# The last output rows of two attentions completed by halves, one quantised input row moved between inner rows, and 9 fillers in place of 19

## The chip, the cores and the metric

The kernel runs on one core of a Trainium2 chip. Time is device microseconds (us) of that core. Below, PE is TensorE, DVE is VectorE, ACT is ScalarE, POOL is GpSimd, and SP is the engine whose queue starts nearly all DMAs. P is 128 partitions, RT = 4 row tiles of 128 tokens make up the 512 tokens, and D = 512 is the width of the model.

## The reference

Six residual steps, each on a layer norm of `x` (2 x 256 x 512, float32). The change touches the end of step 4, the whole of step 3 and the end of step 5.

```python
x = x + _L0_attn_ref(_layernorm(x))            # autocorrelation by FFT, top delays
x = x + _L0_xattn_ref(_layernorm(x), ctx, ...) # quantised product with the context
x = x + _L0_ffn_ref(_layernorm(x), w_gate, w_up, w_down)
x = x + _L1_attn_ref(...)                      # 32 query heads, 8 key heads, head 128
x = x + _L1_xattn_ref(...)                     # 16 query heads, 4 key heads, head 96
x = x + _L1_ffn_ref(...)                       # 8 experts, top 2

# _L0_ffn_ref: every operand quantised in blocks of 32 along the contraction
gate, up = _mx_linear(x, w_gate), _mx_linear(x, w_up)   # fp6 of x, fp4 of w, 512 -> 1376
inter = silu(gate) * up
return _mx_linear(inter, w_down)                        # fp6 of inter, 1376 -> 512

# _L1_attn_ref, _L1_xattn_ref: softmax(q k^T / sqrt(hd)) v, heads joined, @ wo.T
```

## The kernel before, in words

Every engine has its own instruction stream, written out by hand; the engines meet at counting semaphores (`s["..."]`), and each waits in program order. No scheduler or planner moves anything, so an engine that waits holds up all that stands behind it in its stream.

**The feed-forward part** (step 3). For each of 4 row tiles r, DVE first quantises the layer-normed row `H[:, r]` into `HQ[:, r]` (`quantised_row`: the three instructions L1251, L1256, L1263). PE transposes it into PSUM bank 6 or 7 (`ffn_input`, L1712), ACT copies it out (`quantised_out`, L828). PE then makes `gate(r)` in banks 0 to 2 and `up(r)` in banks 3 to 5 (`half_products`, L1750), ACT takes Silu of the gate (`gate_tanh`, L852). What is called inner row r is the next stretch on DVE: gate times up (L1392), a block maximum (L1150), three small instructions, and the quantising triple L1255, L1256, L1263, which ends in `IQ`. PE transposes `IQ` in two parts through bank 6 (`inner_transposed`, L1772; ACT copies them out, L858), and makes `down(r)` in bank 7: the residual row through an identity (L1778) and 11 products (L1781). ACT writes bank 7 back to `X` (`down_out`, L880), and DVE takes the statistics of that row for the next layer norm (`down_stats`, L1127). In this stage PE works ahead: `gate(r+2)` stands behind the first part of `inner_transposed(r)`, and `up(r+2)` behind its second part. Before the last inner row, PE transposes the finished rows 0 and 1 of the next layer norm (L1623), ACT copies them (L886), and PE makes the new values of the next attention from them (`new_values1`, L1797). On POOL, `weight_lo` (L658) subtracts the rounded part of a query weight tile as soon as ACT has written that part (L735).

**The end of an attention** (`attention` on PE, ACT and DVE, used for steps 4 and 5). The last of the heads' groups ends with the output projection of four heads for each row tile r into bank `LAST_BANKS[r]` (`project_out`). Every product of the two attentions is three matmuls (`product`, L1834 to L1836): high by high, high by low, low by high. The values of the last head come only now (`last_head_values`), in two halves of 256 tokens, half 0 for rows 0 and 1, half 1 for rows 2 and 3. Of each half ACT copies the high part out of PSUM (L1015) and DVE the low part (L1513). Between the end of its last unit and these two copies ACT has other work, `prepare`: the rounded parts of the next step's weights (L1029 in the first attention, L1057 in the second). In the second attention DVE has a `prepare` too (L1560). Then DVE adds each finished output row to `X` (`output_added`, L1456) and takes its statistics (`row_stats`, L1127, with two aggregations L1131 and the variance L1133 after every second row). The layer norm follows: POOL's power (L626), DVE's `H` rows (L1122), and PE's transposes of them (L1623). Ahead of these transposes PE runs `keep_running(19)`, 19 products of the identity with itself (L1616) that nobody reads; they are called fillers below, and the trace has two matmul records for each.

## Time and profile before

| | before |
|---|---|
| median of 3 runs | 1201.78 us (1201.77 to 1203.25) |
| the profiled execution | 1202.33 us, its span 1200.1 us |
| mean granted TensorE clock | 0.976 |
| PE busy | 1114.4 us, 93% of the span |
| DVE, ACT, POOL busy | 875.7, 604.9, 489.7 us |
| chain that ended last | PE 77%, DVE 12%, ACT 4%, issue 3%, POOL 2%, DMA 1% |

The trace is of one execution, so its times are held against its own 1202.33 us; the span leaves 2.2 us of it outside. In the timelines a row begins with the start of a group of instructions and its length, and ends in brackets with the idle time of that engine before it and what ended it. A granted clock of 1.00 is 2.4 GHz, 0.50 is 1.2 GHz. The feed-forward part runs from about 174 to 241 us, the first attention ends at about 808 us, the second at about 1100 us.

### The profile page before, as it was taken

What the parts mean: (1) busy time and instruction counts of PE and PEld (TensorE: products, weight loads), DVE (VectorE), ACT (ScalarE), POOL (GpSimd) and SP (SyncE); (2) the same over time, 40 slices, a digit from 0 to 9 for tenths busy, and PEclk for the clock granted to TensorE, in tenths of its full rate; (3) what the DMA queues carried; (4) which work ended last, traced back from release to release, by engine and by line L of the source; (5) the groups of instructions that cost most, each with busy time, mean ns of one, the idle gap of its engine ahead of it and who ended that gap; (6) DMA issues with size and microseconds to landing.
All of it is one profiled execution on the core that took longest, in us unless ns stands there. A gap on an engine that the chain in (4) does not pass through costs nothing.

```text
span 1200.1 us, 17819 instructions
## 1 busy us (share of the span) xinstructions
PE 1114.4 (93%) x5934; PEld 891.7 (74%) x5934; DVE 875.7 (73%) x1480; ACT 604.9 (50%) x1231; POOL 489.7 (41%) x360
## 2 busy tenths in 40 slices
PE   3977867898999999999999999999899999989998
PEld 2433333377888888888888888787888889888887
DVE  6999988769868777787868777647676676655444
ACT  2523443345656656565646565543665655552110
POOL 2370000124655545464646555452656565550000
PEclk9788988899999999999999999999999999999999
DMA  8364144220010011111010100141103020211231
GB/s 322 125 220 140 53 154 165 76 84 18 19 58 27 23 52 31 52 31 44 26 57 17 41 16 14 62 140 34 54 19 91 18 86 4 50 55 48 70 105 70
DMA packets 41813, 83.12 MB, mean 69 GB/s; under 512 B 10211, under 2 KB 18916, under 8 KB 38564
## 3 DMA queue, kind: packets, MB, share of 16 engines
q1 hardware_dynamic: 40164, 77.24, 19.7%
q0 software_dynamic: 1600, 5.24, 1.4%
q8 instruction: 29, 0.48, 0.2%
q14 instruction: 20, 0.16, 0.0%
HBM read 71.59 MB, written 10.22 MB: 68 GB/s over the span
## 4 chain that ended last, share of the span: by engine, by line
PE 77%; DVE 12%; ACT 4%; issue 3%; POOL 2%; DMA 1%; SPq 0%; ACTq 0%; DVEq 0%; POOLq 0%
PE PS L1834 21%; PE PS L1836 20%; PE PS L1835 20%; PE PS L1965 9%; PE PS L1797 1%; PE PS L1641 1%; ACT arena L951 1%; PE PS L1623 1%; PE PS L1781 1%; ACT PTH L966 1%; DVE arena L1263 1%; PE PS L1692 1%; PE PS L1808 1%; DMA arena<-in_ctx 1%; PE PS L1750 1%
## 5 line engine op out<-in xcount | busy, mean ns | idle before, releaser
L673 POOL TENSOR_TENSOR arena<-arena,rsum 128x768 f32<-128x768 f32 x192 | 283.3, 1476 | 371.7 <-DVE rsum L1434 371.7
L966 ACT ACTIVATE PTH<-PS 128x384 fp32r<-128x384 f32 x384 | 168.0, 490 | 252.4 <-PE PS L1965 251.9
L1429 DVE TENSOR_REDUCE nmax<-PS 128x1 f32<-128x768 f32 x192 | 183.0, 953 | 117.2 <-PE PS L1836 116.1
L1479 DVE TENSOR_TENSOR PTL<-PS,PTH 128x384 fp32r<-128x384 f32 x384 | 194.5, 547 | 7.9 <-ACT PTH L966 7.2
L951 ACT ACTIVATE arena<-PS,nmax 128x768 f32<-128x768 f32 x192 | 174.2, 908 | 40.3 <-DVE nmax L1429 40.2
L1965 PE MATMUL PS<-identf,arena 128*128 128x128 f32 x1152 | 158.7, 273 | 7.4 <-DVE PTL L1479 3.7
L1965 PEld LDWEIGHTS PS<-identf,arena 128*128 128x128 f32 x1152 | 130.2, 140 | 11.0 <-POOL arena L673 5.5
L1834 PE MATMUL PS<-PTH,VSH 128*128 128x512 f32 (+1 forms) x198 | 81.0, 409 | 2.4 <-DVE OTL L1450 2.0
L658 POOL TENSOR_TENSOR WQL<-arena,WQH 128x512 fp32r<-128x512 f32 x44 | 57.2, 1302 | 60.2 <-ACT WQH L735 60.2
L1836 PE MATMUL PS<-PTH,VSL 128*128 128x512 f32 (+1 forms) x198 | 76.4, 386 | 0.0
L1834 PE MATMUL PS<-WOH,OTH 128*128 128x512 f32 (+1 forms) x180 | 74.2, 412 | 2.1 <-DVE OTL L1450 2.0
L1834 PE MATMUL PS<-HTH,WQH 128*128 128x512 f32 x176 | 73.6, 418 | 2.8 <-issue 2.8
L1835 PE MATMUL PS<-PTL,VSH 128*128 128x512 f32 (+1 forms) x198 | 76.0, 384 | 0.0
L1434 DVE RECIPROCAL rsum<-psum_exp 128x1 f32<-128x1 f32 x192 | 31.5, 164 | 58.9 <-ACT arena L951 51.5
L1835 PE MATMUL PS<-WOL,OTH 128*128 128x512 f32 (+1 forms) x180 | 71.0, 394 | 0.0
L1836 PE MATMUL PS<-WOH,OTL 128*128 128x512 f32 (+1 forms) x180 | 70.8, 394 | 0.0
L658 POOL TENSOR_TENSOR WOL<-arena,WOH 128x512 fp32r<-128x512 f32 (+1 forms) x48 | 69.8, 1454 | 0.0
L1836 PE MATMUL PS<-HTH,WQL 128*128 128x512 f32 x176 | 69.6, 396 | 0.0
L1835 PE MATMUL PS<-HTL,WQH 128*128 128x512 f32 x176 | 69.5, 395 | 0.0
L1444 DVE TENSOR_TENSOR QTL<-arena,QTH 128x512 fp32r<-128x512 f32 x37 | 62.3, 1685 | 9.6 <-ACT QTH L943 9.6
L1834 PE MATMUL PS<-PTH,VH 128*96 128x256 f32 x192 | 57.0, 297 | 3.5 <-DVE OTL L1450 3.5
L1836 PE MATMUL PS<-PTH,VL 128*96 128x256 f32 x192 | 54.5, 284 | 0.0
(274 smaller groups left out, 2559.2 us busy)
## 6 DMA issues: line engine op xcount, KB each, us to landing
arena<-in_wo SPq DMA_DIRECT2D x12, 1024.0 KB, 4.8
arena<-in_wq SPq DMA_DIRECT2D x44, 256.0 KB, 2.6
arena<-in_expert_w SPq DMA_DIRECT2D x8, 1024.0 KB, 4.8
arena<-in_wgu SPq DMA_DIRECT2D x11, 512.0 KB, 4.4
arena<-v_dram SPq DMA_DIRECT2D x8, 384.0 KB, 3.4
arena<-in_wd SPq DMA_DIRECT2D x4, 704.0 KB, 4.7
arena<-in_ctx SPq DMA_DIRECT2D x4, 512.0 KB, 3.5
arena<-in_ctx_t SPq DMA_DIRECT2D x2, 1024.0 KB, 10.7
```

Of the source, the lines that this page charges most:

```text
L658: pool.tensor_tensor(fr(lo), raw, hi, ALU.subtract).then_inc(s["w_ready"], heads)
L673: pool.tensor_tensor(PR[:, u % 4, :], PR[:, u % 4, :], rsum[:, u % 4:u % 4 + 1].broadcast_to([P, KEYS]), ALU.mult).then_inc(s["pn_ready"], 1)
L951: act.activation(PR[:, slot, :], SC[pair][:, 0:KEYS], ACT.Exp, bias=nmax[:, slot:slot + 1], accum_out=psum_exp[:, slot:slot + 1]).then_inc ...
L966: act.activation(fr(PTH[:, (u // 4) % 2, 3 * half:3 * half + 3, u % 4 * P:(u % 4 + 1) * P]), bank(B_PT[half])[:, 0:3 * P].rearrange("p (k ...
L1429: dve.tensor_reduce(nmax[:, slot:slot + 1], SC[pair][:, 0:KEYS], AX.X, ALU.max, negate=True)\
L1434: dve.reciprocal(rsum[:, slot:slot + 1], psum_exp[:, slot:slot + 1]).then_inc(s["rsum_ready"], 1)
L1444: dve.tensor_tensor(fr(QTL[:, j, :]), QT[:, j, :], QTH[:, j, :], ALU.subtract)\
L1479: dve.tensor_tensor(fr(PTL[:, (u // 4) % 2, ks, cols]), bank(B_PT[half])[:, 0:3 * P].rearrange("p (k c) -> p k c", k=3), PTH[:, (u // 4) % ...
L1834: pe.matmul(out, fr(xh), fr(yh), start=start, stop=False)
L1835: pe.matmul(out, fr(xh), fr(yl), start=False, stop=False)
L1836: return pe.matmul(out, fr(xl), fr(yh), start=False, stop=stop)
L1965: mm = pe.transpose(bank(B_PT[half])[:, k * P:(k + 1) * P], PR[:, u % 4, c * P:(c + 1) * P], identf[:])
```

## The change

Three things, in four streams.

**Feed-forward part.** Input row 3 is no longer quantised ahead of inner row 0: its three DVE instructions stand behind inner row 1, where `down_stats(0)` stood, and `down_stats(0)` moves behind inner row 2. On PE, `gate(1)` stands between the transposes of input rows 1 and 2, and the transpose of row 3 behind the first part of `inner_transposed(1)`, in bank 7, which `down` uses too, so it waits for `down_used`. ACT's copy of it stands between its copy for that part and the Silu of gate 3.

**Ends of both attentions.** PE projects heads 0 to 2 of rows 0 and 1, makes half 0 of the last head's values, projects heads 0 to 2 of row 2, completes rows 0 and 1, makes half 1, and completes rows 2 and 3. On DVE the additions and statistics of rows 0 and 1 stand ahead of the copy of half 1. The matmuls are the same ones, in another order.

**Fillers.** `keep_running(9)` in place of `keep_running(19)` ahead of the transposes behind each attention.

```diff
@@ ACT, feed-forward part
-            for r in range(1, RT):
-                if r == RT - 1:
-                    gate_tanh(1)
-                quantised_out(r, 6 + r % 2, "hqt_psum", "hqt_ready")
+            quantised_out(1, 7, "hqt_psum", "hqt_ready")
+            gate_tanh(1)
+            quantised_out(2, 6, "hqt_psum", "hqt_ready")
...
                 inner_transposed(r, 0)
+                if r == 1:
+                    quantised_out(3, 7, "hqt_psum", "hqt_ready")
                 if r + 2 < RT:
                     gate_tanh(r + 2)
@@ DVE, feed-forward part
-            for r in range(1, RT):
+            def ffn_input(r):
                 of_row = slice(nb * (r - 1), nb * r)
...
+            for r in range(1, RT - 1):
+                ffn_input(r)
...
-                if r:
-                    down_stats(r - 1)
+                if r == 1:
+                    ffn_input(RT - 1)
+                elif r == 2:
+                    down_stats(0)
+                    down_stats(1)
+                elif r == 3:
+                    down_stats(2)
@@ DVE, end of an attention
-                for r in range(RT):
-                    output_added(first + groups - 1, r, LAST_BANKS[r])
...
+                    for r in range(half * RT // 2, (half + 1) * RT // 2):
+                        output_added(first + groups - 1, r, LAST_BANKS[r])
...
@@ PE, feed-forward part
-                if r >= 2:
-                    pe.wait_ge(s["hqt_ready"], r - 1)
+                if r == 2:
+                    pe.wait_ge(s["hqt_ready"], 1)
+                elif r == 3:
+                    pe.wait_ge(s["down_used"], 1)
...
-            for r in range(1, RT):
-                if r == RT - 1:
-                    gate(1)
-                ffn_input(r)
+            ffn_input(1)
+            gate(1)
+            ffn_input(2)
             up(1)
...
                 inner_transposed(r, 0)
+                if r == 1:
+                    ffn_input(3)
                 if r + 2 < RT:
                     gate(r + 2)
@@ PE, end of an attention
-                for r in range(RT):
+                for r in range(2):
                     project_out(g, r, LAST_BANKS[r], range(GH - 1), last=True)
-                last_head_values(g)
+                last_head_values(g, 0)
+                project_out(g, 2, LAST_BANKS[2], range(GH - 1), last=True)
                 pe.wait_ge(s["ot_half_ev"], 2 if first else 1)
-                for r in range(RT):
-                    if r == RT // 2:
-                        pe.wait_ge(s["ot_ev"], GH * (g + 1))
+                for r in range(2):
                     project_out(g, r, LAST_BANKS[r], range(GH - 1, GH), last=True)
+                last_head_values(g, 1)
+                project_out(g, 3, LAST_BANKS[3], range(2), last=True)
+                pe.wait_ge(s["ot_ev"], GH * (g + 1))
+                project_out(g, 2, LAST_BANKS[2], range(GH - 1, GH), last=True)
+                project_out(g, 3, LAST_BANKS[3], range(2, GH), last=True)
...
-            keep_running(19)
+            keep_running(9)
             transposed(2)
```

On DVE in the feed-forward part, this is how the streams stand, before first; L1251 to L1263 on `H` is an input row, L1392 the start of an inner row, L1263 with 128x1408 its end.

```order
L1251 TENSOR_TENSOR H<-H,arena 128x512 [waits hq_ready]
L1256 TENSOR_SCALAR arena<-H 128x512 [waits dve_chain]
L1263 TENSOR_TENSOR arena<-arena 128x512 [waits dve_chain]
L1392 TENSOR_TENSOR arena<-arena,PS 128x1408 [waits up_psum,tanh_ready,hq_ready]
...
L1263 TENSOR_TENSOR arena<-arena,blkscale 128x1408 [waits iqt_psum,dve_chain]
L1127 BN_STATS stats<-X 128x6 [waits down_used]
L1392 TENSOR_TENSOR arena<-arena,PS 128x1408 [waits up_psum,tanh_ready]
```

Here are the same places of DVE's stream after the change.

```order
L1264 TENSOR_TENSOR arena<-arena,blkscale 128x1408 [waits iqt_psum,dve_chain]
L1252 TENSOR_TENSOR H<-H,arena 128x512
L1257 TENSOR_SCALAR arena<-H 128x512 [waits dve_chain]
L1264 TENSOR_TENSOR arena<-arena 128x512 [waits dve_chain]
L1396 TENSOR_TENSOR arena<-arena,PS 128x1408 [waits up_psum,tanh_ready,hq_ready]
...
L1128 BN_STATS stats<-X 128x6 [waits down_used] x2
```

The input row of three instructions has left the place ahead of the first inner row and stands between inner rows 1 and 2; the statistics that waited there for `down_used` stand one inner row later.

On DVE at the end of the first attention, before: OTL is the low part of the last head's half, L1456 the addition of an output row.

```order
L1513 TENSOR_TENSOR OTL<-PS,OTH 128x256 [waits ot_half_hi]
L1513 TENSOR_TENSOR OTL<-PS,OTH 128x256 [waits ot_hi]
L1456 TENSOR_TENSOR X<-X,PS 128x512 [waits y_psum]
L1127 BN_STATS stats<-X 128x6 [waits y_added]
L1456 TENSOR_TENSOR X<-X,PS 128x512 [waits y_psum]
```

And after the change, at the same place of DVE's stream:

```order
L1522 TENSOR_TENSOR OTL<-PS,OTH 128x256 [waits ot_half_hi]
L1465 TENSOR_TENSOR X<-X,PS 128x512 [waits y_psum]
L1128 BN_STATS stats<-X 128x6 [waits y_added]
...
L1134 TENSOR_SCALAR var_eps<-mean_var 128x2 [waits dve_chain]
L1522 TENSOR_TENSOR OTL<-PS,OTH 128x256 [waits ot_hi]
L1465 TENSOR_TENSOR X<-X,PS 128x512 [waits y_psum]
```

Two additions, two statistics, the aggregation and the variance now stand between the copies of the two halves.

On PE in inner row 1 of the feed-forward part, after the change (L1783 transposes `IQ`, L1721 the input row, L1761 is gate or up):

```order
L1783 MATMUL PS<-identb,arena 128x128 [waits iqt_ready,iq_ready]
L1783 MATMUL PS<-identb,arena 128x128 x7
L1721 MATMUL PS<-identb,arena 128x128 [waits down_used,hq_ready]
L1721 MATMUL PS<-identb,arena 128x128 x3
L1761 MATMUL PS<-arena 128x512 [waits tanh_ready,hqt_ready]
L1761 MATMUL PS<-arena 128x512 x7
```

Before, `gate(3)` followed the first two of these rows directly; now the input row's transposes stand between, with a wait for DVE and one for ACT's copy of bank 7.

## Rows read from the trace of the kernel before

**Rows 1.** Timeline of DVE in the feed-forward part: start, length, group, idle before.
```profile
181.74 0.69 DVE L1251 TENSOR_TENSOR H<-H,arena 128x512 f32<-128x512 f32 x1
...
184.03 1.62 DVE L1392 TENSOR_TENSOR arena<-arena,PS 128x1408 f32<-128x1408 f32 x1
...
189.36 1.63 DVE L1255 TENSOR_TENSOR arena<-arena,blkinv 128x1408 f32<-128x1408 f32 x1
...
205.54 0.70 DVE L1127 BATCH_NORM_STATS2 stats<-X 128x6 f32<-128x512 f32 x1 [2.50 <-ACT X L880]
206.15 1.60 DVE L1392 TENSOR_TENSOR arena<-arena,PS 128x1408 f32<-128x1408 f32 x1
...
211.49 2.26 DVE L1255 TENSOR_TENSOR arena<-arena,blkinv 128x1408 f32<-128x1408 f32 x1
```

**Rows 2.** Timeline of PE in the feed-forward part.
```profile
175.47 6.24 PE L1750 MATMUL PS<-arena 128*128 128x512 bf16 x24 [0.69 <-ACT arena L828]
...
193.72 1.01 PE L1772 MATMUL PS<-identb,arena 128*128 128x128 bf16 x8 [5.46 <-DVE arena L1263]
...
205.16 2.54 PE L1750 MATMUL PS<-arena 128*128 128x512 bf16 x12
...
216.40 1.04 PE L1772 MATMUL PS<-identb,arena 128*128 128x128 bf16 x8 [2.80 <-DVE arena L1263]
...
225.97 7.13 PE L1797 MATMUL PS<-arena,HT 128*128 128x512 f32 x16 [0.97 <-ACT HT L886]
```

**Rows 3.** Timeline of POOL in the feed-forward part.
```profile
202.40 1.76 POOL L658 TENSOR_TENSOR WQL<-arena,WQH 128x512 fp32r<-128x512 f32 x1 [32.91 <-ACT WQH L735]
211.00 1.27 POOL L658 TENSOR_TENSOR WQL<-arena,WQH 128x512 fp32r<-128x512 f32 x1 [6.84 <-ACT WQH L735]
```

**Rows 4.** Stretches of 3 us: busy time (instructions) of PE, PEld, DVE, ACT, POOL; granted clock; DMA.
```profile
122.00:125.00 3.00, 1.87 (x3) 0.97 (x4) 3.00 (x4) 1.07 (x4) 0.00 (x0) 0.76 0.00 0
...
216.00:219.00 3.00, 1.49 (x12) 1.23 (x13) 2.90 (x7) 1.02 (x1) 0.70 (x1) 0.50 0.93 285
219.00:222.00 3.00, 3.00 (x7) 0.95 (x7) 3.00 (x3) 2.90 (x4) 0.00 (x0) 0.50 0.17 64
222.00:225.00 3.00, 3.00 (x17) 1.66 (x15) 2.86 (x5) 0.29 (x2) 1.27 (x1) 0.91 0.00 0
...
288.00:291.00 3.00, 1.66 (x9) 1.28 (x8) 2.95 (x3) 1.14 (x3) 3.00 (x2) 1.00 0.00 0
```

**Rows 5.** Timeline of PE at the end of the first attention.
```profile
787.70 0.47 PE L1834 MATMUL PS<-WOH,OTH 128*128 128x512 f32 x1
...
796.09 0.28 PE L1834 MATMUL PS<-PTH,VSH 128*128 128x256 f32 x1
...
803.17 4.40 PE L1616 MATMUL PS<-identf 128*128 128x128 f32 x38
808.25 2.25 PE L1623 MATMUL PS<-identf,H 128*128 128x128 f32 x16 [0.68 <-DVE H L1122]
```

**Rows 6.** Timeline of DVE there.
```profile
801.01 0.42 DVE L1513 TENSOR_TENSOR OTL<-PS,OTH 128x256 fp32r<-128x256 f32 x1 [1.74 <-ACT OTH L1015]
801.35 0.68 DVE L1456 TENSOR_TENSOR X<-X,PS 128x512 f32<-128x512 f32 x1
802.07 0.69 DVE L1127 BATCH_NORM_STATS2 stats<-X 128x6 f32<-128x512 f32 x1
...
806.57 0.69 DVE L1127 BATCH_NORM_STATS2 stats<-X 128x6 f32<-128x512 f32 x1
```

**Rows 7.** Timeline of ACT there.
```profile
793.46 1.49 ACT L1029 ACTIVATE WK2H<-arena 128x1536 fp32r<-128x1536 f32 x1 [3.82 <-DMA arena<-in_wk]
```

**Rows 8.** Timelines of DVE and PE at the end of the second attention.
```profile
1086.16 2.29 DVE L1560 TENSOR_TENSOR EXWL<-arena,EXWH 128x2048 fp32r<-128x2048 f32 x1 [0.18 <-ACT EXWH L1057]
...
1079.46 0.47 PE L1834 MATMUL PS<-WOH,OTH 96*128 96x512 f32 x1 [2.00 <-DVE OTL L1450]
...
1099.96 2.24 PE L1623 MATMUL PS<-identf,H 128*128 128x128 f32 x16 [0.65 <-DVE H L1122]
```

38 lines of the change are left out of this document (19 added, 19 removed).

## The prediction

> **What bounds the kernel now.** I read the page first: PE is busy 93% of the span and carries 77% of the chain that ended last. So a change that leaves every matmul in place can only win where PE waits, or where it runs at half clock. Next I read the timelines of PE and DVE over the three stretches that the change touches.
>
> In the feed-forward part DVE sets the pace. PE waits 5.46 us for the first `IQ` (at 193.72) and 2.80 us for the third (at 216.40) [rows 2]. Ahead of the first, DVE quantises input row 3 from 181.74 to 184.03, though nobody needs it before `gate(3)` at 205.16 [rows 1, 2]. Ahead of the third, DVE stands still for 2.50 us, until 205.54, waiting for `down_used` with nothing but statistics to do [rows 1]. After the second of these waits PE runs at half clock: the granted clock is 0.50 from 216 to 222 and 0.91 over 222 to 225 [rows 4]. From 225.97 on (`new_values1`) PE has work without a break up to the next attention.
>
> At the end of each attention PE is done with its last product at about 803.4 and then runs 4.4 us of fillers plus 0.68 us of waiting until `H` comes at 808.25 [rows 5]. DVE is late there: it begins with the additions only at 801.35, after the copy of half 1, and needs until 807.26 (806.57 + 0.69) for four rows [rows 6].
>
> **Feed-forward part, step by step.**
>
> The first inner row. Without input row 3, DVE is free at 181.74. Its next wait is `up(0)`, whose 24 matmuls end at 175.47 + 6.24 = 181.71 [rows 1, 2]. So inner row 0 starts at about 181.75, 2.28 us earlier than 184.03, and PE gets its first `IQ` at 191.44 in place of 193.72. PE still waits some 3.9 us before that and I expect half clock after it, as now. All up to the end of inner row 1 moves by 2.28: DVE's 203.04 (205.54 - 2.50) becomes 200.76, and `X` of row 0 written back, 205.54, becomes 203.26.
>
> Input row 3, now behind inner row 1. It takes 184.03 - 181.74 = 2.29 us, so it ends at 203.05 if nothing disturbs it. Something will: POOL's first `weight_lo` of this stage hangs on ACT's stream and moves along, from 202.40 to 200.12. What that does is seen at 211.49: L1255 took 2.26 us beside a POOL instruction of 1.27 us that ran from 211.00, against 1.63 us alone at 189.36 [rows 1, 3]. POOL itself took 1.76 us at 202.40, when DVE was inside L1263. In the trace of before the next DVE instruction was a waiting one, so the turn went to POOL for free; now row 3's first instruction queues directly behind. The loss lies between 0 and 1.27 us; I take 0.95 (POOL's turn from about 200.6 to 201.9 against an issue at 200.8). Row 3 then ends at 204.0.
>
> The Trainium skill has a rule on this ("SBUF — State Buffer", section "SBUF: two separate sides"): a DVE instruction with two SBUF inputs and a POOL instruction that reads SBUF take an exclusive lock, and the loser waits for the whole instruction. The trace agrees (0.63 us lost at 211.49). It speaks against this change, because it moves DVE work into POOL's turns; without it the sum below would be 1.6 us larger.
>
> PE in inner row 1. Behind the first part of `inner_transposed(1)`, PE now waits for row 3 and for bank 7 (203.26), with `gate(3)`, `up(3)` and `down(1)` queued behind. Transposes and ACT's copy are some 1.1 us (0.4 for four transposes, and the 0.69 us that PE waited for the same copy ahead of 175.47 [rows 2]). So `gate(3)` starts between 204.4 and 205.1, against 205.16, and PE ends `down(1)` between 212.85 and 213.55, against 213.60 (216.40 - 2.80). PE's lead of 2.28 us is thus spent here, for nothing lost against before.
>
> DVE in inner row 2. It starts behind row 3, at 203.1 to 204.0, where it started at 206.15. An inner row with its handover to PE takes 193.72 - 184.03 = 9.69 us, so `IQ` would be there between 212.8 and 213.7. POOL's second `weight_lo` falls into this row again (it cost 0.63 us before; it can cost 0 to 1.27); I add 0.8. PE starts on the third `IQ` between 212.9 and 214.9; I take 214.5, which is 1.9 us before 216.40.
>
> The clock behind it. PE's wait ahead of the third `IQ` shrinks from 2.80 us to about 1 us. After waits of such a length the trace mostly shows full clock (1.00 over 288 to 291, with PE busy for 1.66 of 3 us [rows 4]). The half clock cost before: PE busy at half clock 1.49 + 3.00 + 0.54 us (0.18 of the third stretch's 3 us), half of it lost, 2.5 us. This goes too.
>
> Sum: 1.9 + 2.5 = 4.4 us at `new_values1` (225.97 becomes 221.6). The last inner row must not be later than that: DVE reaches the end of it some 13 us after the third `IQ`, at 227.5, and PE wants it after 7.13 us of `new_values1`, at 228.7. All behind it hangs on PE and keeps the 4.4. The bounds of the unknown parts: 6.0 (third `IQ` at 212.9, no POOL turn hurts), 1.5 (214.9 and half clock as before).
>
> **End of the first attention.** The strides of PE are (796.09 - 787.70)/36 = 0.233 us for a matmul of the projection and (803.17 - 796.09 - 12 x 0.233)/36 = 0.119 for one of the values [rows 5]. New order from 787.70: 18 projections to 791.9, half 0 (18) to 794.1, 9 projections to 796.2. ACT may copy half 0 only behind WK2H, which ends at 794.95 [rows 7]; copy and low part are 0.4 us each, so 795.8, in time with 0.4 us to spare. Rows 0 and 1 are complete at 797.6, half 1 at 799.7, six projections of row 3 to 801.1. DVE adds and takes statistics of rows 0 and 1 from 796.9 to 800.2, then copies half 1 by 800.7, also in time. Row 2 is complete at 801.8, row 3 at 803.2, so PE has the same end as now. DVE needs 0.72 + 0.69 us for the last row [rows 6]: done at 804.7 in place of 807.26. Everything behind hangs on that: 2.5 us. Nine fillers take 4.40 x 9/19 = 2.1 us and end at 805.3, half a microsecond before `H`; 19 would have held PE until 807.6 and left 0.6 of the gain. If a copy is late by all its reserve and more, the gain falls to about 1.5.
>
> **End of the second attention.** Same strides from 1079.46. Half 0 is ready at 1085.9, but here DVE's copy stands behind L1560, which ends at 1088.45 (1086.16 + 2.29) [rows 8]. The low part is there at 1088.9, where PE wants it at 1088.0: PE waits about 1.0 us, with everything queued behind. The rest as above but 1.0 later, so 1.4 us of gain: 1099.96 becomes 1098.5.
>
> **The sum.** 4.4 + 2.5 + 1.4 = 8.3 us. The profiled execution's 1202.33 becomes 1194.0; the median of the runs lies 0.55 us below that execution, so 1193.5 us. The DMAs that these stages wait for are issued by other events; the trace shows none that comes last at these places except the one ahead of WK2H, already counted.
>
> **Rivals.**
>
> First rival: the clock falls once more. In inner row 1 PE now waits for row 3, transposes for 0.4 us, and waits for ACT, and in inner row 2 it waits for ACT's copy between the two parts. Against it stand the 288 to 291 us; for it stands the stretch 122 to 125, where PE came out of a sparse stretch of shorter waits and was granted 0.76 [rows 4]. One such fall costs up to 2.5 us: 1196.0.
>
> Second rival: POOL's turns hurt nothing. Then the feed-forward part gives 6.0: 1191.9. Against it stands the row at 211.49.
>
> Third rival, slower than before: half clock at every new thin place, that is behind `gate(3)`, at the third `IQ`, at `new_values1`, and behind the shortened fillers of both attentions. Five times 2.5 us is 12.5, more than the 8.3 gained: 1206. The point from which it decides is the fourth fall. Against it: after both attentions PE is busy up to half a microsecond before `H`, as now (0.68 and 0.65 us of waiting [rows 5, 8]). The Trainium skill ("TensorE: Matmul & The Clock Gate", "What's actually happening") holds that the slow state is the default and activity releases it; by that rule fewer fillers bring the fall nearer. The trace shows only the state with 19.
>
> Fourth: the half copies come late, and the attentions give 1.5 us together where 3.9 are counted: 1195.9.
>
> **How the numbers follow.** The forecast, 1193.5, has 0.48; between 1192.3 and 1194.7 with its own unknowns. The first rival has 0.28 (1195 to 1197.5, by where it falls), the second 0.11, the fourth 0.06, the third 0.03, anything else 0.04. Holding 8 in 10: 1190.9 to 1197.3. A difference of 0.2% (2.4 us) is about what can be told from none. Faster by more: 0.92; within: 0.05; slower: 0.03.
>
> **What would show it.** Right: DVE enters inner row 0 2.3 us earlier; L1127 no longer waits 2.5 us behind inner row 1; L1252 or a neighbour is stretched beside POOL; `gate(3)` starts near 205; the third `IQ` is transposed near 214.5 at full clock and `new_values1` starts near 221.6; `H` is transposed 2.5 us earlier behind the first attention, and PE has a new wait of 1 us at `ot_half_ev` in the second. Wrong: a granted clock of 0.50 between 204 and 222, a PE wait at `ot_half_ev` in the first attention, or a longer stretch anywhere in the attention loops, which the change should only shift.

## The result, and the profile after

| | before | after |
|---|---|---|
| median (lowest to highest), six runs each on one chip | 1202.61 us (1201.77 to 1203.49) | 1198.47 us (1196.03 to 1200.23) |
| ratio to before, 95% interval | 1 | 0.9963 (0.9952 to 0.9975) |
| the profiled execution, its span | 1202.33, 1200.1 us | 1198.69, 1196.5 us |

The change makes the kernel 4.1 us faster. I had forecast 8.3 us and a range that ends at 1197.3, so the time lies outside it.

In the traces I measure three stretches, each from its own start. *Stage* is the feed-forward part from PE's transposes of input row 0 to the start of `new_values1`. *End 1* and *end 2* run from the first projection of the last group of an attention to PE's transposes of `H`. The stretches between them hardly changed (561.73 and 561.71 us up to the first attention's end, 271.21 and 271.07 from there to the second, 100.14 and 100.18 behind it). The changed kernel's stage began 0.88 us later (175.28 in place of 174.40). That is not the change: `att_only` below, which leaves all up to there as before, begins at 175.32.

**Feed-forward part after.** PE's timeline: start, length, group, and in brackets the idle time before it and what ended it.

```profile
175.28 0.43 PE L1721 MATMUL PS<-identb,arena 128*128 128x128 bf16 x4 [3.81 <-DVE arena L1264]
176.40 6.14 PE L1761 MATMUL PS<-arena 128*128 128x512 bf16 x24 [0.69 <-ACT arena L828]
...
192.37 0.88 PE L1783 MATMUL PS<-identb,arena 128*128 128x128 bf16 x8 [3.77 <-DVE arena L1264]
...
204.98 0.40 PE L1721 MATMUL PS<-identb,arena 128*128 128x128 bf16 x4 [1.73 <-DVE arena L1264]
206.07 4.24 PE L1761 MATMUL PS<-arena 128*128 128x512 bf16 x12 [0.69 <-ACT arena L828]
...
215.92 0.61 PE L1783 MATMUL PS<-identb,arena 128*128 128x128 bf16 x8
...
223.16 7.13 PE L1807 MATMUL PS<-arena,HT 128*128 128x512 f32 x16 [0.97 <-ACT HT L885]
```

The first `IQ` comes 17.09 us after the start of the stage, where it came after 19.32 [rows 2]; I had put 17.04. The waits ahead of the first and third `IQ` (5.46 and 2.80 us [rows 2]) have become 3.77 and none. But there are two new waits of 1.73 and 0.69 us around input row 3, and `gate(3)` behind them takes 4.24 us in place of 2.54. The granted clock shows why (stretches of 3 us; busy time of PE, PEld, DVE, ACT, POOL, then the clock):

```profile
204.00:207.00 3.00, 1.33 (x7) 0.64 (x8) 2.93 (x3) 0.95 (x2) 0.00 (x0) 0.87 0.17 46
207.00:210.00 3.00, 3.00 (x11) 1.13 (x9) 2.90 (x4) 0.00 (x0) 0.00 (x0) 0.56 0.31 87
210.00:213.00 3.00, 3.00 (x18) 1.68 (x17) 2.90 (x4) 2.66 (x4) 0.00 (x0) 1.00 0.23 87
```

Half clock has moved from behind the third `IQ` (0.50 over 216 to 222 [rows 4]) to `gate(3)`. DVE and POOL in the same place:

```profile
182.68 1.62 DVE L1396 TENSOR_TENSOR arena<-arena,PS 128x1408 f32<-128x1408 f32 x1
...
201.60 1.75 DVE L1252 TENSOR_TENSOR H<-H,arena 128x512 f32<-128x512 f32 x1
...
212.88 1.63 DVE L1264 TENSOR_TENSOR arena<-arena,blkscale 128x1408 bf16<-128x1408 fp8e4 x1
```
```profile
200.33 2.48 POOL L658 TENSOR_TENSOR WQL<-arena,WQH 128x512 fp32r<-128x512 f32 x1 [29.95 <-ACT WQH L735]
213.61 2.03 POOL L658 TENSOR_TENSOR WQL<-arena,WQH 128x512 fp32r<-128x512 f32 x1 [10.80 <-ACT WQH L735]
```

Row 3's first instruction took 1.75 us in place of 0.69 [rows 1], beside a POOL instruction of 2.48 us (1.76 at the same turn before, 1.27 at the next one [rows 3]). That is 1.06 us lost; I had taken 0.95. POOL's second turn, at 213.61, met DVE inside the last instruction of inner row 2, which kept its 1.63 us: it cost DVE nothing, where I had added 0.8. POOL's own stream is the same before and after the change; its turns move because ACT's roundings do. The stage takes 47.88 us where it took 51.57: 3.7 us gained in this trace, 4.4 forecast.

**First attention's end after.** PE first, then ACT.

```profile
784.87 0.47 PE L1846 MATMUL PS<-WOH,OTH 128*128 128x512 f32 x1
...
800.34 2.17 PE L1625 MATMUL PS<-identf 128*128 128x128 f32 x18
803.01 2.25 PE L1632 MATMUL PS<-identf,H 128*128 128x128 f32 x16 [0.50 <-DVE H L1123]
```
```profile
789.97 1.49 ACT L1030 ACTIVATE WK2H<-arena 128x1536 fp32r<-128x1536 f32 x1 [3.16 <-DMA arena<-in_wk]
791.46 0.38 ACT L1016 ACTIVATE OTH<-PS 128x256 fp32r<-128x256 f32 x1
```

18.14 us in place of 20.55 [rows 5]: 2.41 gained, 2.5 forecast, and PE waits for neither half.

**Second attention's end after.** PE, then ACT, then DVE.

```profile
1074.08 0.47 PE L1846 MATMUL PS<-WOH,OTH 96*128 96x512 f32 x1 [1.99 <-DVE OTL L1459]
...
1085.02 0.50 PE L1846 MATMUL PS<-WOH,OTH 96*128 96x512 f32 x1 [2.33 <-DVE OTL L1522]
...
1087.32 0.41 PE L1848 MATMUL PS<-PTH,VL 128*96 128x256 f32 x1
...
1096.32 2.25 PE L1632 MATMUL PS<-identf,H 128*128 128x128 f32 x16 [0.50 <-DVE H L1123]
```
```profile
1080.39 1.92 ACT L1058 ACTIVATE EXWH<-arena 128x2048 fp32r<-128x2048 f32 x1 [2.07 <-DMA arena<-in_expert_w]
1082.21 0.36 ACT L1016 ACTIVATE OTH<-PS 96x256 fp32r<-96x256 f32 x1
```
```profile
1082.34 2.29 DVE L1569 TENSOR_TENSOR EXWL<-arena,EXWH 128x2048 fp32r<-128x2048 f32 x1 [1.70 <-ACT EXWH L1058]
1084.55 0.41 DVE L1522 TENSOR_TENSOR OTL<-PS,OTH 96x256 fp32r<-96x256 f32 x1
```

22.24 us in place of 20.50 [rows 8]: 1.7 us lost where I had forecast 1.4 gained. ACT's second rounding waits 2.07 us for the expert weights, then DVE's low part of them takes 2.29 us, and only then does half 0 get its low part. PE waits 2.33 us, and its clock falls behind the wait (a product of 256 columns takes 0.41 us at 1087.32; it takes 0.28 in [rows 5]).

3.69 + 2.41 - 1.74 - 0.88 + 0.12 (the stretches between) = 3.60 us, the difference of the spans.

### The profile page after: what moved, and what is told of

Same layout as the page of the kernel before. It is cut to its first block, busy times and chain, and to the rows that moved or that the text cites. A ratio compares the mean times of both kernels' runs of the same rounds, so it can differ in the third digit from the quotient of the medians.

```text
span 1196.5 us, 17739 instructions
## 1 busy us (share of the span) xinstructions
PE 1110.3 (93%) x5894; PEld 887.7 (74%) x5894; DVE 877.5 (73%) x1480; ACT 604.7 (51%) x1231; POOL 491.2 (41%) x360
## 4 chain that ended last, share of the span: by engine, by line
PE 77%; DVE 11%; ACT 4%; issue 4%; DMA 2%; POOL 2%; SPq 0%; ACTq 0%; DVEq 0%; POOLq 0%
PE PS L1846 20%; PE PS L1848 20%; PE PS L1847 20%; PE PS L1977 9%; PE PS L1807 1%; PE PS L1650 1%; ACT arena L952 1%; PE PS L1632 1%; DMA arena<-in_expert_w 1%; DMA arena<-in_ctx 1%; ACT PTH L967 1%; PE PS L1792 1%; PE PS L1701 1%; PE PS L1818 1%; PE PS L1761 1%
```

## The experiments

Every kernel was timed beside the kernel before on its own chip, so the ratio is what compares; the medians of before were 1203.44, 1203.36, 1201.70, 1203.17 and 1203.65 us in the five groups. "gate+up(0)" is the length of the first 24 products of the stage (4.70 are 23 records of 24; with all 24, in the later kernels with the same fillers, it is 4.93). Stage and ends are read from the one trace that each kernel left, so they are of one execution: that of `half_first_0`, for example, took 1191.77 us where its median is 1196.05.

| kernel | ratio (95% interval) | gate+up(0) | stage | end 1 | end 2 |
|---|---|---|---|---|---|
| before | 1 | 6.24 | 51.57 | 20.55 | 20.50 |
| after | 0.9963 (0.9952 to 0.9975) | 6.14 | 47.88 | 18.14 | 22.24 |
| ffn_only | 1.0000 (0.9987 to 1.0013) | 7.63 | 50.90 | 20.55 | 22.08 |
| att_only | 0.9963 (0.9951 to 0.9976) | 7.62 | 50.70 | 18.14 | 20.78 |
| first_att | 0.9958 (0.9942 to 0.9973) | 6.62 | 48.29 | 18.14 | 20.49 |
| prep_split | 0.9934 (0.9917 to 0.9952) | 6.61 | 49.69 | 18.13 | 18.11 |
| after_again | 0.9964 (0.9950 to 0.9977) | 6.16 | 47.87 | 18.14 | 20.55 |
| prep_pool | 0.9917 (0.9902 to 0.9932) | 7.58 | 47.41 | 18.13 | 18.14 |
| prep_warm | 0.9935 (0.9921 to 0.9949) | 4.70 | 49.20 | 18.85 | 18.14 |
| both | 0.9950 (0.9936 to 0.9964) | 7.60 | 50.59 | 18.13 | 18.15 |
| ffn_warm | 0.9963 (0.9949 to 0.9976) | 6.61 | 49.68 | 19.39 | 19.20 |
| prep_pool_warm | 0.9924 (0.9910 to 0.9938) | 4.70 | 45.72 | 21.79 | 18.12 |
| before_warm | 1.0008 (1.0000 to 1.0017) | 4.70 | 50.70 | 20.56 | 23.64 |
| fill19 | 0.9964 (0.9951 to 0.9977) | 7.62 | 50.92 | 20.03 | 20.88 |
| half_first | 0.9934 (0.9920 to 0.9948) | 6.31 | 45.52 | 18.13 | 19.67 |
| half_first_warm | 0.9923 (0.9908 to 0.9937) | 4.93 | 45.92 | 18.13 | 18.14 |
| half_first_19 | 0.9934 (0.9921 to 0.9948) | 6.25 | 45.47 | 19.70 | 19.68 |
| half_first_0 | 0.9939 (0.9926 to 0.9953) | 6.61 | 45.83 | 18.13 | 18.14 |
| hfw_19 | 0.9926 (0.9910 to 0.9943) | 4.93 | 45.36 | 19.70 | 19.71 |
| hfw_0 | 0.9922 (0.9906 to 0.9938) | 4.93 | 45.57 | 18.14 | 18.11 |

### The parts of the change alone: ffn_only, att_only, first_att

`ffn_only` is the changed kernel with both attention ends and the 19 fillers as before, `att_only` the kernel before with the new attention ends and 9 fillers. `first_att` takes back the second attention's end alone:

```diff
+                else:
+                    for r in range(RT):
+                        project_out(g, r, LAST_BANKS[r], range(GH - 1), last=True)
+                    last_head_values(g, 0)
+                    last_head_values(g, 1)
...
-            keep_running(9)
+            keep_running(19)
             transposed(3)
```

(`first` in the code is the number of an attention's first group of heads. It is 0 in the first attention, so a condition on `first` holds in the second alone.)

Expected of `ffn_only`:

> The feed-forward part of the change alone: both attentions end in the old order, with 19 fillers. Theory (in the changed kernel the feed-forward part gained 3.7 us in its trace, the first attention 2.4 us, and the second attention lost 1.7 us): about 3.7 us below the kernel before, some 1198.9; new_values1 starts some 48 us after the input-row-0 transposes end as in the changed kernel, gate(3) takes some 4.2 us at a lower clock, and the two attention ends take 20.5 us each as before. Rival A (the attention ends carry all of the gain and the feed-forward gain is a shift given back later): no more than 1 us below before.

Of `att_only`:

> The attention part of the change alone, with 9 fillers; the feed-forward part is that of before. Theory: first attention end 18.1 us in place of 20.55, second one 22.2 in place of 20.5, together 0.7 us below before in its trace; if the expert weights land early in this kernel's runs, up to 3.5 us below. Rival B (the halves order is dear in itself, or 9 fillers let the clock fall behind the transposes): the first attention end gains less than 1.5 us, or new_values/first projection behind it shows a granted clock below 0.9, and the time is not below before.

Of `first_att`:

> The changed kernel with the end of the second attention in its old order and with 19 fillers there; everything else as changed. Theory (the second attention's new order loses 1.7 us because ACT's copy of half 0 hangs behind the rounding of expert weights that wait for a DMA): that end takes 20.5 us again, 1.7 us faster than the changed kernel in the trace, 1196.7 median, and runs lie closer together than those of the changed kernel. Rival C (the loss was one late landing in the profiled execution only, the median gains there as forecast by 1.4 us): 1 to 1.5 us slower than the changed kernel.

The feed-forward part alone gives nothing that can be measured (0 ± 1.6 us), the attention part alone as much as the whole change (4.4 us, 2.9 to 5.9). That is more than its theory had (0.7 us, or up to 3.5 with early weights, which the interval still holds) and more than its own trace, whose two ends are 2.1 us shorter together. My theory of the feed-forward part fell, and so did its reading of the changed kernel's trace: its stage of 47.88 us was a favourable execution. The trace of `ffn_only` shows an unfavourable one, in three places. PE:

```profile
176.48 7.63 PE L1761 MATMUL PS<-arena 128*128 128x512 bf16 x24 [0.69 <-ACT arena L828]
...
207.62 2.55 PE L1761 MATMUL PS<-arena 128*128 128x512 bf16 x12 [0.69 <-ACT arena L828]
...
217.21 0.62 PE L1783 MATMUL PS<-identb,arena 128*128 128x128 bf16 x8 [1.26 <-DVE arena L1264]
...
220.51 3.75 PE L1792 MATMUL PS<-arena 128*128 128x512 bf16 x11
```

and DVE in it:

```profile
184.25 1.62 DVE L1396 TENSOR_TENSOR arena<-arena,PS 128x1408 f32<-128x1408 f32 x1 [1.75 <-PE PS L1761]
...
213.50 1.99 DVE L1257 TENSOR_SCALAR arena<-arena 128x1408 fp8e4<-128x1408 f32 x1
```

First, `gate(0)` and `up(0)` took 7.63 us, and DVE waited 1.75 us for them. In `att_only` they took 7.62 too, and there DVE waited for nothing, because row 3 stood in between:

```profile
183.84 1.08 DVE L1263 TENSOR_TENSOR arena<-arena 128x512 bf16<-128x512 fp8e4 x1
184.96 1.62 DVE L1392 TENSOR_TENSOR arena<-arena,PS 128x1408 f32<-128x1408 f32 x1
```

Second, `gate(3)` ran at full clock (2.55 us), so ACT reached the next rounding early and POOL's second turn fell into inner row 2, where DVE's conversion took 1.99 us in place of 0.89. Third, PE then waited 1.26 us for the third `IQ`, and the clock fell behind that wait (eleven products of `down(2)` in 3.75 us; twelve of that size took 2.54 at 205.16 [rows 2]).

The second end of `ffn_only`, in the old order, missed its forecast too: 22.08 us in place of 20.5. The clock falls there at the first projection (0.57 over 1079.5 to 1083.5), behind a wait of 2.00 us that every kernel has; in `before_warm`, also in the old order, it stays down longer (23.64 us). This fall comes with either order (`half_first` below has it in the new one).

`first_att` fell between its theory (1.7 us below the changed kernel) and the rival (1 to 1.5 above): 0.6 us below, an interval of some 2.4 us either way. It does not decide. It differs from `ffn_only` in the first attention's end alone and is 5.1 us faster in the timed runs (2.6 to 7.5), where that end is 2.4 us shorter in the traces; what makes the rest is open.

### The half copy ahead of the rounding: prep_split

```diff
@@ ACT, second attention
-                prepare()
+                prepare(0)
...
                        .then_inc(s[hi], 1)
+                    if first and half == 0:
+                        prepare(1)
@@ DVE
                 expert_lo(0, 0)
-                expert_lo(1, 1)
...
             transposed(3)
+            expert_lo(1, 1)
```

> The changed kernel, where in the second attention ACT copies half 0 of the last head between its roundings of expert weights 0 and 1, and DVE's low part of expert weight 1 stands behind the next layer norm's transposes. Theory: PE's wait of 2.33 us ahead of completing rows 0 and 1 goes, the clock stays at 1.00 there, and the end of the second attention takes about 18.1 us like that of the first, 4 us less than in the changed kernel's trace: median about 1195. If the copy of half 1 now meets the late landing instead, the wait moves to ot_ev and 1 to 2 us of it stay: 1196.5. Rival D (not the landing but the order of PE's matmuls or the fewer fillers cost the time there): within 0.7 us of the changed kernel.

PE's wait is gone, and end 2 takes 18.11 us as end 1 does. ACT in this trace, then PE where it completes row 0:

```profile
1082.85 0.38 ACT L1016 ACTIVATE OTH<-PS 96x256 fp32r<-96x256 f32 x1 [2.30 <-PE PS L1850]
1083.13 1.90 ACT L1060 ACTIVATE EXWH<-arena 128x2048 fp32r<-128x2048 f32 x1
```
```profile
1084.73 0.40 PE L1848 MATMUL PS<-WOH,OTH 96*128 96x512 f32 x1
```

An early landing is not what removed the wait: the second half of the expert weights landed 8.30 us after its issue here, and 8.46 in the changed kernel.

The ratio falls from the changed kernel's 0.9963 to 0.9934, 3.5 us (with the two intervals, 0.9 to 6.1), as the theory had it. In all later kernels with this edit and 9 fillers or none, end 2 takes 18.11 to 18.15 us, save `half_first` (19.67), where the clock falls at the first projection. So the order of PE's matmuls costs nothing; the copy's place on ACT and DVE did.

The changed kernel again, as an anchor for the group that follows:

> The changed kernel once more, on the chip of the following three, as their anchor. Theory: 0.9963 of before again, and a trace with PE's wait of about 2.3 us ahead of completing rows 0 and 1 in the second attention; the feed-forward part, from the transposes of input row 0 to new_values1, anywhere between 47.9 and 50.9 us, by where TensorE's clock falls. Rival (the changed kernel's second attention was disturbed only once): no wait at ot_half_ev, and 1 to 2 us faster.

Its trace has the wait (2.15 us), without a fall of the clock: end 2 in 20.55 us. The expert weights' second rounding began 8.72 us after their DMA was issued, 8.88 in the first trace and 8.94 in `att_only`, but 7.32 to 7.37 in before, `ffn_only` and `first_att`, and 7.36 and 7.47 in `ffn_warm` and `fill19`, where PE waited only 0.79 and 0.92. In the five traces with this wait, the wait is that time less 6.55 to 6.57 us. I sized the term from one landing, 7.32, the earliest of these, for which this gives 0.8 us; I had forecast 1.0. With the early landing of `ffn_warm`, end 2 took 19.20 us, 1.3 less than before, where I had counted on 1.4.

### POOL's turns, the first row, row 3's place: prep_pool, prep_warm, both

Each is `prep_split` with one edit. `prep_pool` rounds the four query weights behind the last inner row:

```diff
@@ ACT, inner row r
-                act.wait_ge(wq_in[r], 16)
-                weight_hi(WQ[:, r], WQH[:, r])
+                for j in ((), (), (), range(GH))[r]:
+                    act.wait_ge(wq_in[j], 16)
+                    weight_hi(WQ[:, j], WQH[:, j])
@@ POOL
+            layer_norm(3, (0,))
             for j in range(GH):
-                if j == GH // 2:
-                    layer_norm(3, (0,))
                 weight_lo(q_weights(0, j), WQL[:, j], WQ[:, j], WQH[:, j])
```

> prep_split, and the four query weights are rounded by ACT behind the last inner row instead of one per row, so that POOL's low parts of them come later than input row 3 and inner row 2. Theory 1 (POOL's two turns, 1.06 us at row 3 and 1.1 us in inner row 2, set DVE back, and DVE sets PE's third wait): row 3's first instruction takes 0.69 us again, IQ of inner row 2 is ready some 2 us earlier, PE does not wait there, the feed-forward part takes 47.0 us from the transposes of row 0 to new_values1 and the median falls by 1.5 to 2.5 us against prep_split. Theory 2 (the clock decides: PE waits or runs at half clock once in inner rows 1 and 2 whatever POOL does): the feed-forward part stays at 48 to 50 us and the median within 0.8 us of prep_split. Loss possible: the late weights hold up the first attention's queries; then the time is above prep_split.

The trace has what theory 1 asked for. The ratio is 2.0 us lower than `prep_split`'s, which fits it, but the intervals leave 0.8 above to 4.8 below; it is 5.7 us lower than the changed kernel's on the same chip. DVE:

```profile
184.05 1.62 DVE L1398 TENSOR_TENSOR arena<-arena,PS 128x1408 f32<-128x1408 f32 x1 [1.70 <-PE PS L1763]
...
202.96 0.68 DVE L1254 TENSOR_TENSOR H<-H,arena 128x512 f32<-128x512 f32 x1
...
212.23 0.90 DVE L1259 TENSOR_SCALAR arena<-arena 128x1408 fp8e4<-128x1408 f32 x1
```

Row 3 and the conversion take their 0.68 and 0.90 us again. PE transposes the third `IQ` at 215.22 without a wait, and the clock does not fall there. The stage takes 47.41 us although `gate(0)` and `up(0)` were slow in this execution (DVE waited 1.70 us). POOL's four turns come at 235.15, together. They stretch a small instruction of DVE (the variance, 1.29 us in place of 0.17), but the way from `new_values1` to end 1 is no longer than in the changed kernel (561.75 and 561.71 us).

All eight kernels with this edit (those named `half_first` and `hfw` below have it too) have a granted clock of 1.00 over 200 to 224 us in their traces. In each of the twelve others it falls once in that stretch, at `gate(3)` or at the third `IQ`. Here is the clock of `prep_pool` there:

```profile
204.00:222.00 18.00, 14.79 (x87) 7.85 (x87) 16.92 (x19) 9.36 (x14) 0.70 (x1) 1.00 0.37 114
```

What this is worth in time is less sure: `half_first`, with the edit, is level with `prep_split`, without it (0.9934 both). The edit also takes three roundings from ACT in these inner rows; that POOL is what mattered is read from DVE's two instructions and was not tested apart from ACT.

`prep_warm` adds fillers where PE waits ahead of the stage:

```diff
+            keep_running(12, 0)
             pe.wait_ge(s["ectx_ev"], 16)
...
             ffn_input(0)
+            keep_running(2, 0)
```

> prep_split with 12 fillers on PE where it waits ahead of input row 0 of the feed-forward part, and 2 more ahead of gate(0). Theory 1 (in the changed kernel DVE has nothing left to do when up(0) runs at half clock after PE's wait of 2.9 to 3.9 us, so the 0.5 to 1.75 us that DVE waits for up(0) are lost; in the kernel before row 3 covered them): gate(0) and up(0) take 5.2 us together in place of 6.6 to 7.6, DVE starts inner row 0 without a wait, 0.5 to 1.7 us earlier after the transposes of row 0 than in the traces so far, and the median falls by 0.5 to 1.2 us against prep_split. Theory 2 (a fall that is avoided here comes at the next wait): up(0) is fast, but new_values1 stands as far behind the transposes of row 0 as in prep_split (49.7 us) and the median stays within 0.5 us.

The first 24 products run at full clock and DVE has no wait, so the stage is 0.5 us shorter than in `prep_split`'s trace, but the third `IQ` is late by POOL's turn as before and the clock falls there. The median is level with `prep_split`, as theory 2 had it.

`both` quantises row 3 between inner rows 0 and 1:

```diff
-                if r == 1:
+                if r == 0:
                     ffn_input(RT - 1)
```

> prep_split, and input row 3 quantised by DVE between inner rows 0 and 1 in place of 1 and 2; PE transposes it behind gate(2). Theory (the place matters: behind inner row 1 it holds up gate(3) through PE's queue and lets the clock fall there): PE has no wait for row 3, gate(3) takes 2.54 us, the feed-forward part 47 to 48.5 us, the median 0.5 to 1.5 us below prep_split. Rival (the row costs DVE the same 2.3 us wherever it stands, and PE waits for the second IQ instead): a wait of 1 to 2 us ahead of the second IQ and the median within 0.5 us of prep_split.

The rival won: PE waits 1.13 us for the second `IQ` and 1.63 for the third, the stage takes 50.59 us. The ratio is 1.9 us above `prep_split`'s, within the two intervals, so the timed runs do not decide between the two places; the trace shows no gain.

### Is it the clock at gate(3)? ffn_warm

```diff
                 if r == 1:
+                    pe.wait_ge(s["tanh_ready"], 3)
+                    keep_running(7, 0)
                     ffn_input(3)
+                    keep_running(3, 0)
```

> The changed kernel with 7 fillers on PE ahead of the transposes of input row 3 and 3 behind them, where it waits 1.73 and 0.69 us. Theory of the prediction (the fall of the clock at gate(3), 4.24 us in place of 2.54, costs 1.7 us at new_values1): gate(3) takes 2.54 us, the feed-forward part takes 46.2 us from the transposes of row 0 in place of 47.9, and the median falls by 1.4 to 1.7 us against the changed kernel. Theory now (two bounds stand side by side: with a fast gate(3), ACT rounds the query weight earlier, POOL's second turn falls into inner row 2 and makes IQ late by 1.1 us, PE waits some 1.3 us and its clock falls there instead): gate(3) takes 2.54 us, DVE's conversion in inner row 2 about 2.0 us in place of 0.89, the feed-forward part 48 to 50 us, the median from 0.7 below to 1.5 above the changed kernel's 1198.3.

This is the prediction's first rival put to the test. (The fillers write into bank 0, so they wait until ACT has read `gate(2)` there.) `gate(3)` took 2.33 us (11 records of 12), at full clock; DVE's conversion and PE's wait behind it:

```profile
212.35 2.00 DVE L1257 TENSOR_SCALAR arena<-arena 128x1408 fp8e4<-128x1408 f32 x1
```
```profile
216.06 0.62 PE L1783 MATMUL PS<-identb,arena 128*128 128x128 bf16 x8 [1.25 <-DVE arena L1264]
```

The stage took 49.68 us, and the ratio is the changed kernel's own. Taking away the fall at `gate(3)` gained nothing: without it POOL's second turn strikes, PE waits, and the clock falls at the third `IQ`. Two bounds stand side by side; with POOL's removed, in the traces of `prep_pool`'s edit above, both the wait and the fall are gone.

### Cover: before_warm and prep_pool_warm

The same 12 and 2 fillers, on the kernel before and on `prep_pool`.

> The kernel before with the same 12 and 2 fillers ahead of input row 0 and of gate(0). Theory (before, input row 3 on DVE covers up(0) whether it runs at full or at half clock, so PE's speed there is worth nothing): gate(0) and up(0) take 5.2 us together, DVE begins inner row 0 directly behind row 3 as before, the feed-forward part takes 50.5 to 51.6 us, and the median is within 0.5 us of before. Rival (up(0) is on the path in both kernels): 0.5 to 1.5 us faster.

> prep_pool with the 12 and 2 fillers ahead of input row 0 and of gate(0). Theory (up(0) at half clock is what DVE waits 1.70 us for in prep_pool's trace, and nothing else comes last there): that wait goes, the feed-forward part takes 45.7 to 46.4 us in place of 47.4, and the median lies 0.5 to 1.6 us below prep_pool's 1192.3, at 1190.7 to 1191.8. Rival (the fall comes at a later wait): 47 us or more, and within 0.5 us of prep_pool.

Before, the 24 products in 4.70 us are worth nothing: DVE begins inner row 0 at 184.61, behind row 3 (183.49 + 1.09), and the ratio is 1.0008, which is 1.0 us slower (0 to 2.0). On `prep_pool` the stage falls to 45.72 us, as expected, but the median does not fall. The reason stands at end 1, 21.79 us long: ACT, then PE.

```profile
790.68 1.49 ACT L1032 ACTIVATE WK2H<-arena 128x1536 fp32r<-128x1536 f32 x1 [6.28 <-DMA arena<-in_wk]
792.07 0.37 ACT L1016 ACTIVATE OTH<-PS 128x256 fp32r<-128x256 f32 x1
```
```profile
782.46 0.47 PE L1850 MATMUL PS<-WOH,OTH 128*128 128x512 f32 x1
...
792.95 0.50 PE L1850 MATMUL PS<-WOH,OTH 128*128 128x512 f32 x1 [1.87 <-DVE OTL L1524]
```

The rounding ahead of the half copy waits for a weight DMA here too. It began 5.21 us after the issue of its DMA in the changed kernel, 5.41 to 6.18 in `after_again`, `prep_pool`, before and `att_only`, and 6.90, 7.44 and 8.33 in `prep_warm`, `ffn_warm` and `prep_pool_warm`, with waits of PE of 0.44, 0.93 and 1.87 us. In `ffn_only`, `first_att`, `prep_split` and `both` it began after 4.39 to 4.72 us, in `fill19` after 6.50, without a wait. So PE waits where that time is over some 6.5 us, by the difference. In `before_warm`, in the old order, it began after 9.09 us and end 1 took 20.56 us as before.

### The half copy in the first attention: half_first, half_first_warm

```diff
-                    if first and half == 0:
+                    if half == 0:
                         prepare(1)
```

with the first attention's `prepare` cut in two as well, WK2H in the second part. `half_first` is `prep_pool` with it, `half_first_warm` has the 14 fillers too.

> prep_pool, and in the first attention too ACT copies half 0 of the last head ahead of WK2H, the rounding that waits for a DMA. Theory (the half copy behind a rounding that waits for a weight DMA is the fault in both attentions; in the first it struck in the traces of prep_warm, ffn_warm and prep_pool_warm with waits of 0.44, 0.93 and 1.87 us, and not in the others): the first attention's end takes 18.1 us whenever WK2H starts, and the median stays at prep_pool's ratio of 0.9917 or goes up to 1 us below it. Rival (WK2H now holds up the copy of half 1): a wait of 1 us or more at ot_ev in the first attention, and slower than prep_pool.

> half_first with the 12 and 2 fillers ahead of input row 0 and of gate(0). Theory (prep_pool_warm gained 1.7 us in the feed-forward part and lost 3.7 us at the end of the first attention, where the weight DMA was late): with the half copy out of the way it keeps the gain: the feed-forward part takes 45.7 us, the first attention's end 18.1 us, and the median is 1 to 1.7 us below half_first. Rival (the stage wins and the stretch up to the first attention gives it back): 45.7 us there, but within 0.5 us of half_first.

End 1 takes 18.13 us in both. WK2H now begins behind the copy, 6.98 and 6.97 us after the issue of its DMA. But in these two traces its weights landed early, after 5.25 and 6.12 us, so they do not put the edit to the test. `hfw_0` below, which has the same edit, does: there they landed after 7.80 us, and WK2H waited. ACT in `hfw_0`:

```profile
788.91 0.38 ACT L1016 ACTIVATE OTH<-PS 128x256 fp32r<-128x256 f32 x1 [4.64 <-PE PS L1854]
790.04 1.49 ACT L1034 ACTIVATE WK2H<-arena 128x1536 fp32r<-128x1536 f32 x1 [0.75 <-DMA arena<-in_wk]
794.53 0.38 ACT L1016 ACTIVATE OTH<-PS 128x256 fp32r<-128x256 f32 x1 [3.00 <-PE PS L1854]
```

PE waited for neither half, and its end 1 took 18.14 us. In that one trace the mechanism is shown; its worth in timed runs is not: `half_first` (0.9934) lies above `prep_pool`, within the intervals, and its own trace has two falls of the clock elsewhere (1.5 us at end 2, 1.2 in the first attention's loop). `half_first_warm` and `prep_pool` are level at 0.9923 and 0.9917, some 9.5 us below before and 5 below the changed kernel; they beat both. `half_first_warm` is 1.3 us below `half_first`, as expected, but the intervals leave 1.1 above to 3.7 below.

### The fillers: fill19, half_first_19, half_first_0, hfw_19, hfw_0

```diff
-            keep_running(9)
+            keep_running(19)
```

at both ends, on the changed kernel, on `half_first` and on `half_first_warm`; the last two also with none.

> The changed kernel with 19 fillers at both attention ends in place of 9. Theory of the prediction (19 would hold PE 1.8 to 1.9 us longer than H needs, at each of the two ends): each end 1.8 us longer, 20.0 us for the first, and the median 3 to 3.7 us above the changed kernel, about 1201.7. Rival (fewer fillers let the clock fall behind the transposes, and 19 give that back): less than 1.5 us above it.

> half_first with 19 fillers at both attention ends. Theory of the prediction (19 hold PE 1.9 us longer than H needs, at each end): 20.0 us for each end in the trace, and 3 to 3.8 us above half_first in the median. Rival (as fill19's median suggested, which lay no higher than the changed kernel's although its first attention end took 20.03 us: the longer fillers spare a fall of the clock later): the two ends take 20.0 us, and the median is within 1 us of half_first.

> half_first without any fillers at the two attention ends. If 9 are needed for the clock: PE is idle for 2.7 us ahead of the transposes of H, these take 4.5 us in place of 2.25 or the products behind them run at half clock, and the median is 1 to 3 us above half_first. If they are not: within 0.7 us of half_first.

> half_first_warm, whose timed runs lay closest together (four of five between 1192.7 and 1193.1), with 19 fillers at both attention ends. From the traces of half_first_19 and half_first: each end 1.5 us longer up to the transposes of H, 0.34 us of it given back behind (no wait ahead of the transposes): 2.4 us in all, so 1195.3 us, or a ratio of 0.9943, if the fillers do nothing else. Rival (longer fillers spare falls of the clock that the trace of a single execution need not show): 1193 us, 0.992, as half_first_warm.

> half_first_warm without fillers at the two attention ends, on the chip of hfw_19. If only PE's time before H counts: as half_first_warm (1193, 0.992) or up to 0.9 us above (transposes of H at half clock, 3.14 us in place of 2.25 in half_first_0), and about 2 us below hfw_19. Rival (fillers keep the clock and buy back what they cost): 1 us or more above half_first_warm, and no faster than hfw_19.

With 19, end 1 takes 1.6 to 1.9 us longer in every trace, where 1.9 was forecast. No timed pair shows it: 0.9964 with 19 against 0.9963 with 9, 0.9934 against 0.9934, and on `half_first_warm` 0.9926 with 19 against 0.9923 with 9 and 0.9922 with none. The first two pairs rule out the 3 us and more that I had expected (they leave some 2.3 us either way); the third, with 2.4 us expected, does not. Some 0.3 us an end comes back at once (the transposes of `H` then take 1.91 us and not 2.25, and nothing is waited for ahead of them). What gives back the rest is open: a trace shows one execution, and falls of the clock of 1.2 to 2.3 us come and go in the loops (below). Without fillers the transposes behind end 1 run at half clock for a while (`half_first_0`):

```profile
800.69 3.14 PE L1636 MATMUL PS<-identf,H 128*128 128x128 f32 x16 [2.51 <-DVE H L1127]
```
```profile
801.00:804.00 3.00, 3.00 (x18) 2.86 (x16) 1.65 (x4) 0.77 (x2) 0.19 (x1) 0.56 0.45 191
```

## Why the prediction was wrong, step by step

- **First inner row, 2.28 us earlier**: right in the changed kernel's trace (2.23), but taken from one length of `gate(0)` and `up(0)`. I had named the wait for `up(0)` and put its end at 181.71 from one trace. These 24 products take 6.1 to 7.6 us by the clock (4.9 with fillers ahead of them), and row 3 was the cover for that. With 7.6 the step gives 0.6 us.
- **Row 3 beside POOL, 0.95 us**: right (1.06). The rule that I drew on in the Trainium skill ("SBUF — State Buffer", "SBUF: two separate sides") fits row 3's first instruction, which has two inputs: 1.75 us beside POOL, 0.68 once POOL's turns are moved. The conversion in inner row 2 was stretched in the same way, 2.00 us and 0.90, though it has only one tensor to read; the rule as I had put it does not speak of that.
- **POOL's second turn, 0.8 us**: nothing in the changed kernel's trace, 1.1 us where `gate(3)` ran at full clock. I had tied POOL's turns to ACT's stream, but not ACT's stream to the clock of `gate(3)`.
- **Third `IQ` at 214.5, and "the clock behind it" does not fall, 2.5 us**: this step failed. The fall was not removed; it came at `gate(3)` or at the third `IQ`, in one trace or the other. I had held that behind a wait of about 1 us the clock stays up, from one stretch of the trace (288 to 291 us); behind 1.26 us in `ffn_only` it fell. The waits that I had put on PE at `gate(3)` myself (1.73 and 0.69 us in the result) I left to a rival. Over the six traces that have the feed-forward part as changed and nothing else in it (`after`, `after_again`, `first_att`, `prep_split`, `ffn_only`, `fill19`) the stage takes 49.3 us in the mean, against 51.0 in the three with the old order (before, `att_only`, and `before_warm` with its fillers): 1.7 us where I had 4.4, and never 4.4. In the timed runs `ffn_only` gives 0 (± 1.6). The second rival's 6.0 us (POOL's turns hurt nothing) is what comes once they are moved: 45.4 to 45.9 us with `prep_pool`'s edit and without a long wait for `up(0)`.
- **First attention, 2.5 us**: right (2.41) where the weight DMA is early. The reserve was sized about right for the landing it was taken from (0.6 us, where I had 0.4), but the landing moved: later ones took it all and up to 1.9 us more.
- **Second attention, 1.4 us**: this step failed in its size. The copy was placed right, behind the rounding, and PE's wait named, but sized 1.0 us from one early landing; it was 2.33, 2.15 and 2.37 us in three traces with late landings and 0.8 to 0.9 in two with early ones, and once it let the clock fall. I had also written that no DMA but the one ahead of WK2H comes last at these places; here the expert weights' did, and in the trace of before ACT's second rounding had already waited 0.56 us for them. Moving the copy is worth 3.5 us in timed runs (0.9 to 6.1).
- **Fillers, 1.9 us an end**: right in the trace, not borne out by the timed runs; open.
- **The rivals** were priced as if only one could come. The first (1196.0) and the fourth (1195.9) came together, and both at once were given no chance. By the traces 2.7 us of the feed-forward term are missing (4.4 - 1.7) and 2.1 of the second attention's (end 2 took 21.2 us in the mean of `after`, `after_again` and `att_only`: 0.7 lost for 1.4 gained): 8.3 - 2.7 - 2.1 = 3.5 us, where 4.1 were measured. The timed runs divide it otherwise: 0 (± 1.6) for the feed-forward part, and 4.4 (2.9 to 5.9) for the attentions, where I had 3.9. So both ways the feed-forward step failed. The second attention's shortfall rests on the traces and on `prep_split`, and how much of the missing time it made in the timed runs stays open.

## What to carry to other kernels

Work that stands ahead of a wait may be cover for a time that varies; before moving it, look at how long the hidden work can take (here 24 products in 4.9 to 7.6 us, a DMA in 4.4 to 9.1 us) and not only how long it took in the one trace. What the critical path needs next should not stand on a queue behind an instruction that waits for a DMA. And where a clock fall is counted as gone, ask which wait is the next longest: as long as two bounds stand side by side, removing one of them (`ffn_warm`) moves nothing.

## What the runs showed of the hardware

- One and the same load lands at different distances: the second half of the expert weights landed 6.9 to 7.2 us after its issue in eleven traces and 8.3 to 8.7 in nine, and never between; the other weight DMA (WK2H's) landed after 4.4 to 9.1 us.
- TensorE's clock falls in some executions where it does not in others, though the instructions there are the same. The changed kernel itself had a fall at end 2 in one of its two traces (behind a wait of 2.33 us) and none in the other (2.15 us). Between 846 and 864 us, which no edit touches, the mean granted clock is 0.91 or 0.92 in 14 of the 20 traces and 1.00 in six; the stretch from end 1 to end 2 is 270.9 to 271.5 us in the former with 9 fillers at end 1 and 269.6 to 269.7 in the three of the latter that have these. So single traces of this kernel differ by some 1.5 us for each such place.
- Where PE was idle 2.51 us ahead of the transposes of `H`, the granted clock fell to 0.56 behind it in the first attention (3.14 and 3.41 us for 2.25); the same idle time at end 2 did no harm (2.25 us). The Trainium skill ("TensorE: Matmul & The Clock Gate", "What's actually happening") calls the slow state the default that activity releases; the trace agrees at end 1, and no run here shows why end 2 was spared.
